# Sending the next group's first maxima rows ahead of a quarter of the stack loads

**Profiler page.** One profiled execution on the slowest core, in us unless ns is written; L12 is line 12 of the kernel. 1 busy time (PEld: TensorE's weight loads), 2 busy tenths in 40 slices (PEclk: granted clock), 3 DMA queues, 4 the chain that ended last, 5 costly groups with the idle time before them and its releaser, 6 DMA issues. The chain is left out here.

```text
span 3345.8 us, 61280 instructions
## 1 busy us (share of the span) xinstructions
PE 3040.3 (91%) x19520; PEld 1974.7 (59%) x19520; DVE 2471.4 (74%) x4286; ACT 1498.0 (45%) x1975; POOL 528.4 (16%) x684
## 2 busy tenths in 40 slices
PE   6756998998999989989989999599999999999999
PEld 5643444444444444444444443488888888888888
DVE  6857776777787778677877784577777777777776
ACT  2221565665666566566666667222222322222221
POOL 5650011101110111011101111511121111111110
PEclk9975797888898899688998999799999999999999
DMA  5873011111111121112011201201100011001000
GB/s 181 292 248 95 24 49 49 34 44 51 53 35 45 50 53 36 38 49 60 25 50 48 60 8 42 89 26 32 40 26 27 26 31 29 26 28 42 28 7 13
DMA packets 186190, 183.15 MB, mean 55 GB/s; under 512 B 32176, under 2 KB 131888, under 8 KB 185904
## 3 DMA queue, kind: packets, MB, share of 16 engines
q1 hardware_dynamic: 185904, 179.29, 18.3%
HBM read 109.98 MB, written 69.21 MB: 54 GB/s over the span
## 5 line engine op out<-in xcount | busy, mean ns | idle before, releaser
L840 DVE TENSOR_REDUCE at_part<-at_psm 128x1 f32<-128x512 f32 (+5 forms) x1584 | 1355.6, 887 | 426.2 <-PE at_psm L901 343.3
L773 ACT ACTIVATE at_probs<-at_pss 128x1024 f32<-128x1024 f32 (+3 forms) x1280 | 1081.2, 894 | 653.2 <-PE at_pss L885 648.5
L901 PE MATMUL at_psm<-at_k,at_q 48*128 48x512 f32 (+2 forms) x3584 | 854.3, 394 | 149.2 <-DVE at_part L840 96.0
L901 PEld LDWEIGHTS at_psm<-at_k,at_q 48*128 48x128 f32 x3584 | 487.2, 204 | 781.8 <-DVE at_part L840 578.5
L885 PE MATMUL at_pss<-at_q,at_k 50*128 50x512 f32 (+3 forms) x2560 | 649.8, 433 | 31.7 <-DMA at_q<-m_all 27.0
L970 PE MATMUL at_pso<-at_probs,at_v 128*32 128x512 f32 (+3 forms) x5120 | 672.4, 601 | 0.3 <-POOL at_probs L731 0.2
L1188 ACT ACTIVATE fe_silu<-fe_psg 128x512 f32<-128x512 f32 x256 | 153.0, 598 | 894.9 <-PE fe_psu L1411 894.5
L1411 PE MATMUL fe_psg<-fe_x2s,fe_w_ex 128*128 128x512 f32 x1536 | 405.1, 398 | 20.7 <-DVE fe_h_f L1298 11.1
L1411 PE MATMUL fe_psu<-fe_x2s,fe_w_ex 128*128 128x512 f32 x1536 | 402.3, 396 | 0.0
L885 PEld LDWEIGHTS at_pss<-at_q,at_k 50*128 50x128 f32 x2560 | 341.8, 207 | 94.8 <-ACT at_probs L773 37.0
L1423 PE MATMUL fe_psd<-fe_w_ex,fe_h 128*128 128x256 f32 x3072 | 393.3, 284 | 0.7 <-DVE fe_x L1312 0.7
(11 more groups left out here) (117 smaller groups left out, 1706.0 us busy)
## 6 DMA issues: line engine op xcount, KB each, us to landing
v_all<-pr_v SPq DMA_DIRECT2D x64, 256.0 KB, 4.2
at_q<-q_hi SPq DMA_DIRECT2D x256, 64.0 KB, 2.3
at_k<-k_hi SPq DMA_DIRECT2D x256, 64.0 KB, 2.3
at_v<-v_all SPq DMA_DIRECT2D x64, 256.0 KB, 3.7
pr_x<-in_L_attn_x_dram SPq DMA_DIRECT2D x16, 512.0 KB, 4.4
q_hi<-pr_qk_h SPq DMA_DIRECT2D x16, 512.0 KB, 2.8
q_lo<-pr_qk_l SPq DMA_DIRECT2D x16, 512.0 KB, 3.7
k_hi<-pr_qk_h SPq DMA_DIRECT2D x16, 512.0 KB, 4.6
```

The lines of the kernel that those rows point to most:

```text
L773: act.activation(probs[u % RING][:, 2 * half:2 * half + 2, first:], ps_s[half][:, :, first:], ACT.Exp, scale=HD ** -0.5).then_inc(exp_read ...
L840: dve.tensor_reduce(out, values, AX_X, ALU.max).then_inc(reduced, 1)
L901: ins = pe.matmul(ps_m[:, bank, first:first + many * P], q_st[k][stack, h // 2, query:query + P], k_st[k][stack, h // 2, key:key + many * ...
```

**Timings so far.**

| | us |
|---|---|
| median of 3 runs | 3336.9 |
| runs, lowest to highest | 3324.29 to 3363.77 |
| profiled execution, own time | 3347.51 |
| its span | 3345.8 |
| busy: PE / PEld | 3040.3 / 1974.7 |
| busy: DVE / ACT / POOL | 2471.4 / 1498.0 / 528.4 |
| the 16 groups of attention, about | 319 to 2110 |

**Reference program.**

```python
x = x + attn(layernorm(x), wq, bq, wk, bk, wv, bv, wo, bo)
x = x + ffn(layernorm(x), Wg, Wu, Wd, Wr, temperature)

# attn: B, S, D = 4, 2048, 256; H, hd = 16, 16
scores = einsum('bhqd,bhkd->bhqk', q, k) / sqrt(hd)
scores = where(causal, scores, finfo.min)
out = einsum('bhqk,bhkd->bhqd', softmax(scores), v)      # then @ wo + bo

# ffn: E, I = 8, 256; weights from sigmoid(x @ Wr / temperature)
h = silu(einsum('btd,edi->beti', x, Wg)) * einsum('btd,edi->beti', x, Wu)
out = einsum('bte,betd->btd', weights, einsum('beti,eid->betd', h, Wd))
```

**Modification.** In SyncE's program for a group, the transfers of the next group's tile 3 maxima are issued ahead of the loads of quarter 1, not behind them. Nothing else differs; the transfers are the same.

```diff
                 store_output(n, 2)
                 if not very_first:
                     store_reciprocals(n - 1)
+                if after:
+                    store_maxima(n + 1, 1 - k, 3)
                 if load:
                     next_quarter(n, k, 1)
-                if after:
-                    store_maxima(n + 1, 1 - k, 3)
                 store_output(n, 1)
                 if load:
                     next_quarter(n, k, 0)
```

**After the run.** The edit saved 3.2% of the run time.

The kernel with the maxima rows sent first takes 3225.35 us, the median of 4 runs (3212.23 to 3253.45), against 3330.6 us for the kernel before (3316.28 to 3363.77). The ratio is 0.9682 with a 95% interval of 0.958 to 0.9783. The profiled executions have spans of 3210.5 and 3345.8 us.

The account below looks back on a forecast made before the run. It took attention as TensorE and VectorE side by side, held up by TensorE's stall at group turns and the low clock after it. Some 32 us of stall plus 56 us of clock made 88 us, or 3249; predicted 3250 us, range 3200 to 3315.

Parts of the forecast that it names:

- The stall goes: TensorE's turns between groups: with the maxima stored first, the read lands 7 us early and the 2.02 us wait disappears.
- What the stall costs by itself: Waits for the maxima at nearly all 15 turns: 15 x 2 to 2.5 us, some 32 us counted as saved.
- What the clock gives back: Half-clock stretch of some 30 us behind a stall costs about 10 us; 7 turns x 8 us, 56 us, regained.
- the 8 plus 2: At a turn without the loop's pause: 8 us back from the clock, plus the stall of 2 to 2.5 us.
- Nothing at the turns where the loop jumps: Half the turns, at TensorE's loop: the 2.78 us pause stays and may lower the clock; no clock gain counted.
- The other side: Low clock comes anyway at the loop's pause, later and longer: 10 us more at 7 turns, near 3375 us; slower: 0.04.

**Why the prediction was right in direction and size, and where its terms were off.**

**The main cause.** TensorE's idle time of 2 to 3 us at each turn between groups drops its clock from 2.4 to 1.2 GHz for some 10 to 50 us, and the change takes that idle time away; this is the main source of the gain of 105 us. Before the change TensorE waited for the row maxima at 11 of 15 turns, and at each of the 11 the clock fell within 2 us of the end of the wait. After it no such wait is left, and the clock falls at none of these turns. The run that shows the cause leaves the changed order of the transfers as it is and makes TensorE wait 2.6 us at each turn for GpSimd: it took 3347.79 us against 3225.35 for the changed kernel, 122 us for 37.7 us of pauses, and the low time (the time at 1.2 GHz), over 14 periods of one group each, rose from 80 to 278 us (343 before the change). The other half of the proof keeps the old order and gives TensorE matmuls to do in the wait: in the periods without a jump of its loop the low time fell from 31.7 to 7.6 us each, though VectorE still stood idle for 2.7 us. In the periods with the jump, where the pause at the loop is left, it did not fall (28.5 us, 22.8 before). The added matmuls cost most of the time that they save, so that kernel took 3303.82 us, against 3323.43 us without them; but the changed kernel with the same matmuls took 3299.18 us, so once TensorE is busy in the wait, the two orders of the transfers differ by less than the spread of the runs.

**The clock around one wait.** At the turn at 1113 us before the change the granted clock is 1.00 ahead of the wait of 2.02 us and 0.50 behind it. The Trainium skill, page "TensorE: Matmul & The Clock Gate", section "HAM oscillation — how this bites in real kernels", describes a kernel in which a wait for a transfer in each step sends TensorE's clock back to half, every time anew. This trace agrees in that.

**The stall goes: right.** The prediction had the read landed 7 us before it is needed. In the trace the store leaves 0.26 us after the rows are written, the reads are issued 10 us before the matmul that needs them, and no wait for them is left, where there were 27.0 us in 11 waits before.

**What the stall costs by itself: oversized.** The prediction took 15 waits at their full length, about 32 us. There were 11, 27.0 us together: at three further turns the clock was already at half some us ahead of the turn, and TensorE had no wait there, nor at the last turn. Two periods of the changed kernel, both with a pause at the loop, price the low clock: 112.82 us with 27.1 us of low time against 104.42 us with 4.2, so 8.4 / 22.9 = 0.37 us for each us. The 14 periods lost 343 - 80 = 263 us of low time, worth an estimated 97 us, and became 1561.98 - 1448.32 = 113.7 us shorter in all. That leaves 17 us for the waits themselves. The price is uncertain: two periods before the change, both without a jump, 123.36 us with 54.3 us of low time and 109.38 with 24.1, give 0.46, by which the clock alone makes up all of it. So the waits themselves were worth between nothing and 17 us.

The Trainium skill, page "TensorE: Matmul & The Clock Gate", section "Terms", puts the penalty of time at half rate at about half of it; as an estimate that would be 131 us for the 263. Here it cost somewhat less, 0.37 to 0.46 us for each us, and the measurement decides. A likely reason, not tested, is that at the full clock VectorE is the fuller engine (5.68 of 6 us in the window ahead of the turn, TensorE 5.35).

**What the clock gives back: undersized.** The prediction gave 56 us to it, 8 us at 7 of the turns; the estimate above gives at least 97 of the 113.7 us. In the six periods without a jump of the loop the low time fell from 31.7 to 0.7 us and the period from 113.0 to 100.7 us, 12.3 us and not the 8 plus 2. Not all of the low time stood behind a wait: 246 us of the 343 did, and the rest was in the stretches at three turns without a wait and in short dips elsewhere. Of that rest 89 us went too, and some 50 us came back with the pauses put back; how the turns bring it on is not shown.

**Nothing at the turns where the loop jumps: wrong.** The prediction said that the pause of 2.78 us where TensorE goes round its loop stays and may still take the clock down, so that these turns give back nothing of the clock. The pause stayed (2.5 to 3.0 us before, 3.2 to 3.6 us after), and the clock did fall at it, but for less time: 12.1 us per period against 22.8, and the period fell from 113.3 to 107.9 us. What the pause still costs was shown by writing TensorE's loop out: those periods then took 101.9 us, and the kernel 3176.93 us.

**The sum.** The prediction was 3250 us, by 88 us of gain; the medians gave 3225.35 us and 105 us. The two wrong sizes go against each other, and that the total came out near is in part luck: by the price of 0.37, 15 us too much for the waits and some 40 us too little for the clock turn 88 us into the 114 us by which the 14 periods of the two profiled executions differ. Another 21 us of their 135 lie ahead of the first of these periods (it begins at 496.11 us before and at 475.10 us after). The profiled executions lie further apart than the medians because that of the changed kernel was the fastest of its four.

**The other side.** The prediction feared a low clock that comes later, at the pause of the loop, and for longer. It did come once: the seventh period, which holds such a pause, took 109.12 us with 13 us of low time before and 112.82 us with 27 us after. The other 13 were shorter or, in the last, the same.

**What to carry to other kernels.**

Price a short idle time of TensorE by the granted clock behind it, not by its length: here waits of 2 to 3 us came with a loss of about 8 us per group. When a trace shows half the clock after a stall, look for the transfer that the stall waits for, and move it ahead of bulk loads in the same queue if its data is ready and theirs is not urgent. To test whether the clock is the cause, put the same idle time back from another engine, without touching the transfers; filling the wait with idle work tests it too, but the filler has its own price.

**What the runs showed of the hardware that was not expected.**

- A jump of TensorE's loop makes a pause that the profile puts down to "issue": 3.56 us in one turn, six of them in the stage. Writing out the loop of that engine alone took them all away and brought the ratio to the first kernel from 0.9682 to 0.9549. Whether it is the fetching of instructions was not tried.
- The low clock also comes with no long pause before it. In the kernel with the loop written out, TensorE had idle times of 0.15 and 0.50 us only, and the clock was at half from there on for some 17 us. The same happened before the change at 666, 888 and 1789 us, each time just ahead of a turn. Timeline and windows of the former:

```profile
625.51 0.50 PE L901 MATMUL at_psm<-at_k,at_q 48*128 48x512 f32 x2 [0.15 <-DVE at_part L840]
627.43 0.77 PE L901 MATMUL at_psm<-at_k,at_q 48*128 48x512 f32 x2 [0.50 <-DVE at_part L840]
```

```profile
624.00:628.00 4.00, 3.31 (x29) 1.77 (x29) 3.79 (x5) 3.52 (x5) 0.72 (x2) 0.94 0.52 137
628.00:632.00 4.00, 4.00 (x25) 1.68 (x25) 2.17 (x3) 1.60 (x4) 1.19 (x2) 0.50 0.30 77
```

  At that place most turns keep the full clock; what tells them apart stays open.
- Executions of one and the same kernel differ by over 1%, and the clock goes with it: the changed kernel took 3212.23 us at a mean granted clock of 0.960 and 3253.45 us at 0.944. This is as large as many changes are worth, so times of such a kernel should be read beside the granted clock.
